# Gather stage of a two-layer gated block: three of four banks to ScalarE in half of the batches, weight loads issued by two engines

## The chip, the cores and the metric

The kernel runs on one NeuronCore of a Trainium2 chip. The metric is the device time of one execution in microseconds (us). The engines are TensorE (PE in the profile, its weight loads PEld), VectorE (DVE), ScalarE (ACT), GpSimd (POOL) and SyncE (SP). The DMA queue of an engine is written with a q behind it (SPq, ACTq). A difference under about 0.2% cannot be told from no change here.

## What is computed

The reference is a block of two layers over 8 sequences of 512 tokens with 512 features: attention over a short context, a feed-forward net of switched experts, a second attention and a second mixture of experts. The part that the change touches is the gather of the first experts. The 4096 tokens are cut into 128 groups of 32. In every group each of 128 experts (32 experts in 4 sets) picks the one token with the highest logit; the picked token goes through the expert's first weights, a bias and a ReLU:

```python
perm = (logits == jnp.max(logits, axis=-3, keepdims=True)).astype(x.dtype)
permuted = jnp.einsum('bntd,bntes->bnesd', grouped, perm)
inner = jax.nn.relu(jnp.einsum('bnesd,esdf->bnesf', permuted, W1) + b1)
result_permuted = jnp.einsum('bnesf,esdf->bnesd', inner, W2) + b2
```

## The kernel before

The program is a row of phases, each a block in which the five engines run their own instruction lists and meet at semaphores; the lists run in order, and nothing reorders them. The phases are `setup`, `heads_and_choose` (first attention, logits and picks), `groups_experts` (the switched experts), `attention_and_router` and `experts`. `groups_experts` calls `groups_inner` (gather and first weights) and then `groups_results` (second weights and scatter). The change lies wholly in `groups_inner`.

`groups_inner` runs over four **blocks** `c` of 128 features. In each block there are two halves.

*Gather.* Eight batches `b` of 512 tokens. VectorE normalises the four tiles of a batch into a ring `xn` of NX = 4 batches (`normalise`, line 783, four instructions for a batch). TensorE multiplies them by the picks (line 837): 16 matmuls for each batch, four for each of four groups `q` of 32 rows, and each `q` fills a PSUM bank of its own. There are eight banks, so two batches fit; batch `b` may start when the four banks of batch `b - 2` are empty. The banks are emptied into `rows` by copies of 128x512 numbers: ScalarE takes `q` 0 and 1 (line 769), VectorE takes `q` 2 and 3 (line 798). In batches 0 to 3 VectorE normalises batch `b + 4` right behind its two copies; batches 4 to 7 have no such work behind them. The normalised batches 0 to 3 of the next block are made in the second half of this one.

*First weights.* Eight sets `j` of 16 experts. For each set TensorE waits for the set's weights, runs 16 matmuls (line 848), and VectorE adds the result to `inner` (line 808). The weights `f_w` come from HBM as 32 loads of 256 KB, in pieces of 128 bytes, into a ring of WB = 4 sets (line 745). Load `n` may be issued when the matmuls of set `n - 4` are done (semaphore `s_w1`). So the first four sets of a block are loaded ahead, during the gather, and the last four are loaded while the matmuls run. SyncE issues all 32, in order, behind eight small bias loads.

Before the first block, TensorE turns the picks (line 818), ScalarE copies them out of PSUM (line 758), and the bias is turned as well (line 822). After the last block ScalarE applies the ReLU, set by set (line 773).

Of the kernel before, what the change touches and what calls it, by code (L numbers as in the profile page):

```python
# [21 lines left out]
ALU, ACT, AX = mybir.AluOpType, mybir.ActivationFunctionType, mybir.AxisListType  # L22

P = 128
B, S, D = 8, 512, 512
# [3 lines left out]
DC = D // P  # L29
# [675 lines left out]
SETS = 8  # L705
QPS = ES // 4 // SETS
NPS = 4 * QPS
WB = 4


def group_at(t, g):

    return GPT * TPB * (t // TPB) + TPB * g + t % TPB


def groups_inner(nc, k, a):

    QUADS, BANKS, NX = ES // 4, GPT, 4  # L720
    with ExitStack() as cx:
        sb = lambda n, s, d=F32: cx.enter_context(nc.sbuf_tensor("f_" + n, s, d))
        ps = lambda n, s: cx.enter_context(nc.psum_tensor("f_" + n, s, F32))
        sem = lambda n: nc.alloc_semaphore("f_" + n)
        rows = sb("rows", [P, ES, N])
        w = sb("w", [P, WB, NPS, F])
        xn = sb("xn", [P, NX, TPB, P])
        b1_n, b1 = sb("b1_n", [QUADS, P]), sb("b1", [P, QUADS])
        p_a = ps("p_a", [P, 2 * BANKS, 512])
        s_b, s_b1t, s_b1, s_in, s_w = sem("bias"), sem("b1_t"), sem("b1"), sem("inner"), [sem("w%d" % n) for n in range(WB)]  # L730
        s_xn, s_w1, s_w1e, s_relu = sem("xn"), sem("first"), sem("first_added"), sem("relu")
        s_pt, s_pick = sem("picks_turned"), sem("picks_copied")
        s_g, s_ge = [sem("gathered_%d" % q) for q in range(BANKS)], [sem("gathered_copied_%d" % q) for q in range(BANKS)]
        block = cx.enter_context(nc.Block())

        @block.sync
        def _(sp):
            for j in range(SETS):
                sp.dma_start(b1_n[4 * j:4 * j + 4, :].rearrange("a (q f) -> a q f", q=4),
                             a["L0_ffn_b1"][NPS * j:NPS * (j + 1), :].rearrange("(q a) f -> a q f", q=4)).then_inc(s_b, 16)  # L740
            for c in range(DC):
                for j in range(SETS):
                    if SETS * c + j >= WB:
                        sp.wait_ge(s_w1, SETS * c + j - WB + 1)
                    sp.dma_start(w[:, j % WB], a["L0_ffn_W1"][NPS * j:NPS * (j + 1), c * P:(c + 1) * P, :]
                                 .rearrange("e p f -> p e f")).then_inc(s_w[j % WB], 16)

        def gathered(eng, c, b, q):

            eng.wait_ge(s_g[q], B * c + b + 1)  # L750
            at = group_at(TPB * b, q)
            return rows[:, :, at:at + TPB], p_a[:, BANKS * (b % 2) + q, :].rearrange("p (e t) -> p e t", t=TPB)

        @block.scalar
        def _(act):
            for b in range(B):
                act.wait_ge(s_pt, b + 1)
                nc.scalar.activation(k.pick[:, TPB * b:TPB * (b + 1), :], p_a[:, b, :].rearrange("p (t e) -> p t e", t=TPB),
                                     ACT.Copy).then_inc(s_pick, 1)
                if b == 1:  # L760
                    act.wait_ge(s_b1t, 1)
                    nc.scalar.activation(b1[:], p_a[:, 0, 0:QUADS], ACT.Copy).then_inc(s_b1, 1)
            for c in range(DC):
                if c:
                    act.wait_ge(s_w1, SETS * c)
                for b in range(B):
                    for q in (0, 1):
                        to, src = gathered(act, c, b, q)
                        nc.scalar.activation(to, src, ACT.Copy).then_inc(s_ge[q], 1)
            for j in range(SETS):  # L770
                act.wait_ge(s_w1e, SETS * (DC - 1) + j + 1)
                part = k.inner[:, QPS * j:QPS * (j + 1), :]
                nc.scalar.activation(part, part, ACT.Relu).then_inc(s_relu, 1)

        @block.vector
        def _(v):
            def normalise(c, b):
                if B * c + b >= NX:
                    for q in range(BANKS):
                        v.wait_ge(s_g[q], B * c + b - NX + 1)  # L780
                for t in range(TPB):
                    tile = TPB * b + t
                    last = nc.vector.tensor_scalar(xn[:, b % NX, t, :], k.x[:, tile, c * P:(c + 1) * P], k.mean[:, tile:tile + 1],
                                                   k.rstd[:, tile:tile + 1], ALU.subtract, ALU.mult)
                last.then_inc(s_xn, 1)

            normalise(0, 0)
            v.wait_ge(s_b1, 1)
            nc.vector.tensor_copy(k.inner[:], b1[:].unsqueeze(2).broadcast_to([P, QUADS, N])).then_inc(s_in, 1)
            for b in range(1, NX):  # L790
                normalise(0, b)
            for c in range(DC):
                if c:
                    v.wait_ge(s_w1, SETS * c)
                for b in range(B):
                    for q in (2, 3):
                        to, src = gathered(v, c, b, q)
                        nc.vector.tensor_copy(to, src).then_inc(s_ge[q], 1)
                    if b + NX < B:
                        normalise(c, b + NX)  # L800
                if c == 0:
                    v.wait_ge(s_in, 1)
                for j in range(SETS):
                    if c + 1 < DC and j < NX:
                        normalise(c + 1, j)
                    v.wait_ge(s_w1, SETS * c + j + 1)
                    part = k.inner[:, QPS * j:QPS * (j + 1), :].rearrange("p a n -> p (a n)")
                    nc.vector.tensor_tensor(part, part, p_a[:, j, :], ALU.add).then_inc(s_w1e, 1)
                v.wait_ge(s_w1e, SETS * (c + 1))
            v.wait_ge(s_relu, SETS)  # L810

        @block.tensor
        def _(pe):
            mm = nc.tensor.matmul
            for b in range(B):
                for t in range(TPB):
                    tile = TPB * b + t
                    last = nc.tensor.transpose(p_a[:, b, t * ES:(t + 1) * ES], k.pick_t[:, tile * P:(tile + 1) * P], k.ident[:])
                last.then_inc(s_pt, 1)
            pe.wait_ge(s_b, 16 * SETS)  # L820
            pe.wait_ge(s_pick, 1)
            nc.tensor.transpose(p_a[:, 0, 0:QUADS], b1_n[:], k.ident[0:QUADS, 0:QUADS]).then_inc(s_b1t, 1)
            pe.wait_ge(s_b1, 1)
            for c in range(DC):
                for b in range(B):
                    pe.wait_ge(s_xn, B * c + b + 1)
                    if c == 0 and b < 2:
                        pe.wait_ge(s_pick, BANKS * (b + 1))
                    if b >= 2:
                        for q in range(BANKS):  # L830
                            pe.wait_ge(s_ge[q], B * c + b - 1)
                    elif c:
                        pe.wait_ge(s_w1e, SETS * (c - 1) + BANKS * (b + 1))
                    for t in range(TPB):
                        for q in range(BANKS):
                            r = slice(GRP * q, GRP * q + GRP)
                            last = mm(p_a[:, BANKS * (b % 2) + q, :].rearrange("p (e t) -> p e t", t=TPB)[:, :, t],
                                      xn[r, b % NX, t, :], k.pick[r, TPB * b + t, :], start=True, stop=True)
                            if t == TPB - 1:
                                last.then_inc(s_g[q], 1)  # L840
                for q in range(BANKS):
                    pe.wait_ge(s_ge[q], B * c + B)
                for j in range(SETS):
                    pe.wait_ge(s_w[j % WB], 16 * (SETS // WB * c + j // WB + 1))
                    for x in range(4):
                        for q in range(4):
                            r, e = slice(F * q, F * q + F), 4 * q + x
                            last = mm(p_a[r, j, x * N:(x + 1) * N], w[:, j % WB, e, :], rows[:, NPS * j + e, :],
                                      start=True, stop=True)
                    last.then_inc(s_w1, 1)  # L850
# [1362 lines left out]
```

## Time and profile before

| | us |
|---|---|
| three runs: median | 2992.4 |
| lowest and highest | 2990.34 and 2997.18 |
| the profiled execution, its own time | 2987.51 |
| its span, first to last instruction | 2985.8 |
| TensorE busy in the span | 2710.6 (91%) |
| VectorE busy | 1577.1 (53%) |
| ScalarE busy | 873.4 (29%) |
| mean granted TensorE clock, as a share of 2.4 GHz | 0.956 |

The profiled execution is 4.9 us under the median. The stage `groups_inner` lies between 447 and 571 us of the span. The page of the whole program says little on it, since the experts of the second layer, where TensorE is busy nearly all the time, fill most of the span; the rows further down are of this stage alone. A row of the timeline gives start, length, engine, line, operation, tiles and a count, and in brackets the idle time ahead of it with what ended it. On TensorE one matmul of the program on 32-bit data shows as two records, so a batch of 16 matmuls reads x32.

### The profile page before, as it was taken

How to read it: one execution, taken by the hardware profiler on the slowest of the kernel's cores; microseconds unless marked ns; L12 is line 12 of the kernel's file. 1: busy time of each engine (PE TensorE's matmuls, PEld its weight loads, DVE VectorE, ACT ScalarE, POOL GpSimd, SP SyncE). 2: the span in 40 equal slices, each digit the busy share in tenths (PEclk: the TensorE clock that was granted, in tenths of full speed). 3: DMA queues.
4: the chain of work that ended last, by engine and by line, in shares of the span. 5: the costliest groups of instructions: out<-in, count | busy, mean ns of one | idle time of the engine just before them, and what ended most of it. 6: DMA issues, size and time to landing. Idle time of an engine off the chain costs nothing.

```text
span 2985.8 us, 42029 instructions
## 1 busy us (share of the span) xinstructions
PE 2710.6 (91%) x16739; PEld 2191.0 (73%) x16739; DVE 1577.1 (53%) x2922; ACT 873.4 (29%) x1609; POOL 617.5 (21%) x764
## 2 busy tenths in 40 slices
PE   7999967689799849999999999999999999999990
PEld 5777746556454438888888888888888888888880
DVE  4566647645526576346346346346346346346356
ACT  3334323466414303123123123123123123123115
POOL 2111100000100031232232232232232232232112
PEclk9999988899889979999999999999999999999995
DMA  5000004422204413224223224224224124124146
GB/s 185 1 1 1 1 1 73 80 40 44 71 1 167 171 51 99 39 47 103 39 46 103 39 47 103 39 46 105 37 46 106 37 46 107 35 46 103 25 127 232
DMA packets 289882, 200.84 MB, mean 67 GB/s; under 512 B 156361, under 2 KB 223769, under 8 KB 289689
## 3 DMA queue, kind: packets, MB, share of 16 engines
q1 hardware_dynamic: 265637, 155.25, 18.4%
q0 software_dynamic: 21568, 41.97, 7.9%
q8 instruction: 133, 2.18, 0.3%
q10 hardware_dynamic: 2483, 0.95, 0.1%
q14 instruction: 61, 0.49, 0.1%
HBM read 143.04 MB, written 55.05 MB: 66 GB/s over the span
## 4 chain that ended last, share of the span: by engine, by line
PE 49%; DVE 7%; ACT 3%; issue 3%; DMA 1%; SPq 0%; POOL 0%; ACTq 0%; DVEq 0%; POOLq 0%
PE e_p_h L2097 8%; PE e_p_y L2114 8%; PE e_p_h L2099 8%; PE e_p_y L2116 8%; PE e_p_y L2115 8%; PE e_p_h L2098 8%; DVE e_w_tr L1940 1%; DVE e_w_l L1946 1%; DVE e_w_l L1947 1%; ACT e_hid L1890 1%; ACT e_w_h L1868 1%; DVE e_hid_h L1969 1%; ACT e_p_y L1920 1%; ACT e_p_y L1913 1%; DVE e_rows_tr L1953 1%
## 5 line engine op out<-in xcount | busy, mean ns | idle before, releaser
L2097 PE MATMUL e_p_h<-e_rows_h,e_w_h 128*128 128x384 f32 (+1 forms) x1536 | 545.7, 355 | 6.9 <-DVE e_rows_l L2065 5.7
L2099 PE MATMUL e_p_h<-e_rows_h,e_w_l 128*128 128x384 f32 (+1 forms) x1536 | 546.5, 356 | 0.0
L1969 DVE CAST e_hid_h<-e_hid 128x384 fp32r<-128x384 f32 (+1 forms) x384 | 148.8, 388 | 748.9 <-PE e_p_y L2116 541.1
L2098 PE MATMUL e_p_h<-e_rows_l,e_w_h 128*128 128x384 f32 (+1 forms) x1536 | 543.8, 354 | 0.0
L2114 PE MATMUL e_p_y<-e_w_h,e_hid_h 128*128 128x512 f32 x1280 | 506.6, 396 | 0.0
L2115 PE MATMUL e_p_y<-e_w_l,e_hid_h 128*128 128x512 f32 x1280 | 505.1, 395 | 0.0
L2116 PE MATMUL e_p_y<-e_w_h,e_hid_l 128*128 128x512 f32 x1280 | 505.1, 395 | 0.0
L1805 POOL DMA_INDIRECT e_got<-normed_rows,e_index x304 | 311.3, 1024 | 82.0 <-issue 77.4
L2097 PEld LDWEIGHTS e_p_h<-e_rows_h,e_w_h 128*128 128x128 f32 x1536 | 288.9, 188 | 42.8 <-issue 6.0
L1890 ACT ACTIVATE e_hid<-e_p_h,e_b_rest 128x384 f32<-128x384 f32 x256 | 147.5, 576 | 588.5 <-PE e_p_h L2099 489.1
L2098 PEld LDWEIGHTS e_p_h<-e_rows_l,e_w_h 128*128 128x128 f32 x1536 | 288.8, 188 | 31.1
L2099 PEld LDWEIGHTS e_p_h<-e_rows_h,e_w_l 128*128 128x128 f32 x1536 | 288.6, 188 | 20.2
L1800 POOL TENSOR_TENSOR e_pool_gap<-ones 128x1 f32<-128x1 f32 x184 | 48.6, 266 | 1212.1 <-DVE e_y L1987 812.6
L2116 PEld LDWEIGHTS e_p_y<-e_w_h,e_hid_l 128*128 128x128 f32 x1280 | 240.1, 188 | 59.8
L2115 PEld LDWEIGHTS e_p_y<-e_w_l,e_hid_h 128*128 128x128 f32 x1280 | 239.8, 187 | 47.5
L2114 PEld LDWEIGHTS e_p_y<-e_w_h,e_hid_h 128*128 128x128 f32 x1280 | 240.0, 188 | 44.9
L1971 DVE TENSOR_TENSOR e_hid_l<-e_hid,e_hid_h 128x384 fp32r<-128x384 f32 (+1 forms) x384 | 232.0, 604 | 13.3
L1868 ACT ACTIVATE e_w_h<-e_w_tr 128x512 fp32r<-128x512 f32 x128 | 81.2, 635 | 519.9 <-DVE e_w_tr L1940 519.9
L1940 DVE STREAM_TRANSPOSE e_w_tr<-e_w_raw 128x512 f32<-128x512 f32 x128 | 140.2, 1095 | 7.2 <-DMA e_w_raw<-in_L_ffn_fc_w 4.1
L1813 POOL DMA_INDIRECT sum_rows<-e_y,e_index_y x80 | 132.6, 1658 | 29.8 <-issue 29.8
L1890 ACT ACTIVATE e_hid<-e_p_h,e_b_first 128x512 f32<-128x512 f32 x128 | 86.3, 674 | 108.1 <-PE e_p_h L2099 97.5
L1868 ACT ACTIVATE e_rows_h<-e_rows_tr 128x512 fp32r<-128x512 f32 x76 | 48.0, 632 | 225.4 <-DVE e_rows_tr L1953 225.4
(301 smaller groups left out, 3553.3 us busy)
## 6 DMA issues: line engine op xcount, KB each, us to landing
e_w_raw<-in_L_ffn_fc_w SPq DMA_DIRECT2D x512, 64.0 KB, 2.2
e_w_raw<-in_L_ffn_fc_w SPq DMA_DIRECT2D x128, 256.0 KB, 2.8
x_resident<-in_x SPq DMA_DIRECT2D x8, 1024.0 KB, 12.4
f_w<-in_L_ffn_W SPq DMA_DIRECT2D x32, 256.0 KB, 4.0
s_w<-in_L_ffn_W SPq DMA_DIRECT2D x128, 64.0 KB, 2.3
x_rows<-x_resident SPq DMA_DIRECT2D x8, 1024.0 KB, 4.3
normed_rows<-c_area SPq DMA_DIRECT2D x8, 1024.0 KB, 4.4
sum_rows<-c_area SPq DMA_DIRECT2D x8, 1024.0 KB, 6.7
```

Source lines behind the costliest of these rows:

```text
L1805: g.indirect_dma_start(got[:, n % 2, q * P:(q + 1) * P], None, row_parts, bass.IndirectOffsetOnAxis(ap=index[:, q, col:col + 1], axis=0)). ...
L1868: copy = lambda out, src, s: nc.scalar.activation(out, src, ACT.Copy).then_inc(s, 1)
L1890: nc.scalar.activation(hid[:, 0:w], p_h[:, i % (LOOK + 1), 0:w], ACT.Silu, bias=(b1_rest if blk else b1_first)[:, c:c + 1]).then_inc(s_sil ...
L1940: nc.vector.transpose(w1_tr[:].rearrange("p (b q j) -> p q b j", b=DC, q=4), w1_raw[:, c % 2, :].rearrange("p (q i b) -> p q b i", q=4, b= ...
L1969: nc.vector.tensor_copy(hid_h[:, bank, 0:w], hid[:, 0:w]).then_inc(s_hh, 1)
L1971: nc.vector.tensor_tensor(hid_l[:, bank, 0:w], hid[:, 0:w], hid_h[:, bank, 0:w].bitcast(F32), ALU.subtract).then_inc(s_hl, 1)
L2097: mm(o, hi, rows_h[:, b, cols], start=b == 0, stop=False)
L2098: mm(o, hi, rows_l[:, b, cols], start=False, stop=False)
L2099: last = mm(o, lo, rows_h[:, b, cols], start=False, stop=b == DC - 1)
L2114: mm(o, hid_h[:, i % 2, cols], w2_h[:, c, :], start=c == 0, stop=False)
L2115: mm(o, hid_h[:, i % 2, cols], w2_l[:, c, :], start=False, stop=False)
L2116: last = mm(o, hid_l[:, i % 2, cols], w2_h[:, c, :], start=False, stop=c == HC - 1)
```

## The change

In batches 0 to 3 of each block, ScalarE now also empties bank `q` = 2; VectorE keeps `q` = 3 and its four normalise instructions. In batches 4 to 7 the split stays two and two. Copies of bank 2 by ScalarE count on a semaphore of their own (`s_ge2`), and TensorE waits on that one or on the old one according to the batch (`copied`).

The 32 weight loads keep their order and their waits, but even ones are issued by SyncE and odd ones by ScalarE. ScalarE issues loads 1 and 3 as its first work in the stage, and after the last copy of a block the odd loads 5, 7, 9 and 11 counted from the block's first set, each behind its wait on `s_w1`; the last of these waits for the block's last set.

```diff
+        def weights(eng, n):
+            c, j = n // SETS, n % SETS
+            if n >= WB:
+                eng.wait_ge(s_w1, n - WB + 1)
+            eng.dma_start(w[:, j % WB], a["L0_ffn_W1"][NPS * j:NPS * (j + 1), c * P:(c + 1) * P, :]
+                          .rearrange("e p f -> p e f")).then_inc(s_w[j % WB], 16)
...
-            for c in range(DC):
-                for j in range(SETS):
-                    if SETS * c + j >= WB:
-                        sp.wait_ge(s_w1, SETS * c + j - WB + 1)
-                    sp.dma_start(w[:, j % WB], a["L0_ffn_W1"][NPS * j:NPS * (j + 1), c * P:(c + 1) * P, :]
-                                 .rearrange("e p f -> p e f")).then_inc(s_w[j % WB], 16)
+            for n in range(0, SETS * DC, 2):
+                weights(sp, n)
+
+        def by_scalar(b):
+            return 3 if b + NX < B else 2
...
+            for n in range(1, WB, 2):
+                weights(act, n)
...
-                    for q in (0, 1):
+                    for q in range(by_scalar(b)):
                         to, src = gathered(act, c, b, q)
-                        nc.scalar.activation(to, src, ACT.Copy).then_inc(s_ge[q], 1)
+                        nc.scalar.activation(to, src, ACT.Copy).then_inc(s_ge2 if q == 2 else s_ge[q], 1)
+                for n in range(SETS * c + WB + 1, min(SETS * (c + 1) + WB, SETS * DC), 2):
+                    weights(act, n)
...
-                    for q in (2, 3):
+                    for q in range(by_scalar(b), BANKS):
...
+            def copied(q, c, b):
+                if q != 2:
+                    pe.wait_ge(s_ge[q], B * c + b + 1)
+                elif b < own:
+                    pe.wait_ge(s_ge2, own * c + b + 1)
+                else:
+                    pe.wait_ge(s_ge[q], NX * c + b - own + 1)
...
-                            pe.wait_ge(s_ge[q], B * c + b - 1)
+                            copied(q, c, b - 2)
...
-                    pe.wait_ge(s_ge[q], B * c + B)
+                    copied(q, c, B - 1)
```

Here `own` is `B - NX`, 4. VectorE in the gather of the second block, from its first copy on (`f_rows<-f_p_a` is a copy out of a bank, `f_xn<-x_resident` a normalise instruction); before:

```order
L798 COPY f_rows<-f_p_a 128x128x4 x2
L783 TENSOR_SCALAR f_xn<-x_resident,pick_mean,pick_rstd 128x128 x4
L798 COPY f_rows<-f_p_a 128x128x4 x2
L783 TENSOR_SCALAR f_xn<-x_resident,pick_mean,pick_rstd 128x128 x4
L798 COPY f_rows<-f_p_a 128x128x4 x2
L783 TENSOR_SCALAR f_xn<-x_resident,pick_mean,pick_rstd 128x128 x4
L798 COPY f_rows<-f_p_a 128x128x4 x2
L783 TENSOR_SCALAR f_xn<-x_resident,pick_mean,pick_rstd 128x128 x4
L798 COPY f_rows<-f_p_a 128x128x4 x8
```

The same stretch of VectorE in the changed kernel:

```order
L811 COPY f_rows<-f_p_a 128x128x4
L796 TENSOR_SCALAR f_xn<-x_resident,pick_mean,pick_rstd 128x128 x4
L811 COPY f_rows<-f_p_a 128x128x4
L796 TENSOR_SCALAR f_xn<-x_resident,pick_mean,pick_rstd 128x128 x4
L811 COPY f_rows<-f_p_a 128x128x4
L796 TENSOR_SCALAR f_xn<-x_resident,pick_mean,pick_rstd 128x128 x4
L811 COPY f_rows<-f_p_a 128x128x4
L796 TENSOR_SCALAR f_xn<-x_resident,pick_mean,pick_rstd 128x128 x4
L811 COPY f_rows<-f_p_a 128x128x4 x8
```

One copy has gone from ahead of each of the four normalise groups; the eight copies of the last four batches stand as they did.

ScalarE over the whole stage, as the difference of the two kernels (`pick` is the copy of the turned picks, `f_b` that of the bias, `f_w<-in_L_ffn_W` a weight load, `inner<-inner` the ReLU):

```order
-L758 ACTIVATE pick<-f_p_a 128x512 x2
-L762 ACTIVATE f_b<-f_p_a 128x32
-L758 ACTIVATE pick<-f_p_a 128x512 x6
-L769 ACTIVATE f_rows<-f_p_a 128x128x4 x64
-L773 ACTIVATE inner<-inner 128x512 x8
...
+L742 DMA f_w<-in_L_ffn_W 128x16x32 x2
+L769 ACTIVATE pick<-f_p_a 128x512 x2
+L773 ACTIVATE f_b<-f_p_a 128x32
+L769 ACTIVATE pick<-f_p_a 128x512 x6
+L780 ACTIVATE f_rows<-f_p_a 128x128x4 x20
+L742 DMA f_w<-in_L_ffn_W 128x16x32 x4
```

The 64 copies become 20 in each block, and between two blocks' copies ScalarE now issues four weight loads; two more stand ahead of its first copy of picks.

## Rows read from the trace of the kernel before

**Rows 1.** Windows: gather and first weights of blocks 0 to 3 in turn

```profile
core 0: us, PE busy (x) PEld busy (x) DVE busy (x) ACT busy (x) POOL busy (x), PEclk, DMA share, GB/s
456.79:475.28 18.49, 11.82 (x257) 10.30 (x257) 18.29 (x47) 10.39 (x20) 0.00 (x0) 0.82 0.13 21
475.28:486.57 11.29, 7.95 (x256) 6.68 (x257) 8.30 (x23) 0.00 (x0) 0.00 (x0) 1.00 0.80 126
486.57:503.68 17.11, 13.03 (x261) 11.65 (x257) 14.98 (x35) 8.58 (x16) 0.00 (x0) 0.70 0.28 44
503.68:514.73 11.05, 7.96 (x257) 6.68 (x257) 8.20 (x22) 0.00 (x0) 0.00 (x0) 1.00 0.82 129
514.73:531.62 16.89, 10.40 (x261) 9.43 (x258) 14.89 (x35) 8.58 (x16) 0.00 (x0) 0.90 0.28 44
531.62:541.91 10.29, 7.75 (x257) 6.74 (x257) 8.20 (x22) 0.00 (x0) 0.00 (x0) 1.00 0.86 136
541.91:558.86 16.95, 10.45 (x261) 9.48 (x258) 14.63 (x33) 8.58 (x16) 0.00 (x0) 0.90 0.29 45
558.86:571.05 12.19, 7.99 (x256) 6.68 (x256) 5.50 (x8) 4.42 (x7) 0.00 (x0) 1.00 0.56 89
```

**Rows 2.** Waits of TensorE over the stage: in all, times, longest (us)

```profile
PE f_p_a L837 <- DVE f_rows L798: 15.6, 16, 2.2
PE f_p_a L848 <- DMA f_w<-in_L_ffn_W: 12.3, 13, 2.4
```

**Rows 3.** Timeline of block 2's gather

```profile
514.73 2.15 PE L837 MATMUL f_p_a<-pick,f_xn 32*128 32x128 f32 x64
...
515.98 2.06 ACT L769 ACTIVATE f_rows<-f_p_a 128x512 f32<-128x512 f32 x4 [12.85 <-PE f_p_a L837]
516.10 1.29 DVE L798 COPY f_rows<-f_p_a 128x512 f32<-128x512 f32 x2 [0.55 <-PE f_p_a L837]
517.30 1.10 DVE L783 TENSOR_SCALAR f_xn<-x_resident,pick_mean,pick_rstd 128x128 f32<-128x128 f32 x4
517.53 1.17 PE L837 MATMUL f_p_a<-pick,f_xn 32*128 32x128 f32 x32 [0.66 <-DVE f_rows L798]
518.33 1.28 DVE L798 COPY f_rows<-f_p_a 128x512 f32<-128x512 f32 x2
...
519.75 1.17 PE L837 MATMUL f_p_a<-pick,f_xn 32*128 32x128 f32 x32 [1.04 <-DVE f_rows L798]
...
526.41 3.56 PE L837 MATMUL f_p_a<-pick,f_xn 32*128 32x128 f32 x64 [1.05 <-DVE f_rows L798]
...
530.07 1.29 DVE L798 COPY f_rows<-f_p_a 128x512 f32<-128x512 f32 x2 [0.21 <-PE f_p_a L837]
```

**Rows 4.** Timeline of TensorE in block 2's first weights

```profile
531.62 3.70 PE L848 MATMUL f_p_a<-f_rows,f_w 128*32 128x128 f32 x128 [1.64 <-DVE f_rows L798]
...
537.32 1.08 PE L848 MATMUL f_p_a<-f_rows,f_w 128*32 128x128 f32 x32 [0.30 <-DMA f_w<-in_L_ffn_W]
540.02 1.96 PE L848 MATMUL f_p_a<-f_rows,f_w 128*32 128x128 f32 x64 [1.62 <-DMA f_w<-in_L_ffn_W]
```

**Rows 5.** Timeline of TensorE in block 1's gather, at the lower clock

```profile
493.82 8.24 PE L837 MATMUL f_p_a<-pick,f_xn 32*128 32x128 f32 x128 [0.49 <-DVE f_rows L798]
```

**Rows 6.** The weight loads by source line: issue time (ns), time to landing

```profile
L745 SPq DMA_DIRECT2D f_w<-in_L_ffn_W x32: 367/1238/2650, 452.1 to 563.3; - x32
...
DMA to landing us min/median/max: 3.1/4.0/6.0
```

**Rows 7.** Windows (columns as in rows 1): lower clock, loads of 256 KB, peak, loads of 64 KB

```profile
492.05:502.29 10.24, 9.26 (x156) 8.16 (x148) 8.80 (x21) 4.58 (x9) 0.00 (x0) 0.50 0.01 2
505.75:511.75 6.00, 4.59 (x154) 3.78 (x148) 5.82 (x17) 0.00 (x0) 0.00 (x0) 1.00 1.12 177
506.50:507.00 0.50, 0.50 (x29) 0.50 (x24) 0.50 (x2) 0.00 (x0) 0.00 (x0) 1.00 1.39 218
640.00:642.50 2.50, 1.96 (x38) 1.43 (x36) 2.32 (x5) 2.12 (x8) 0.00 (x0) 1.00 0.80 125
```

More of the change, by code:

```diff
@@ L733, in groups_inner @@
         s_g, s_ge = [sem("gathered_%d" % q) for q in range(BANKS)], [sem("gathered_copied_%d" % q) for q in range(BANKS)]
+        s_ge2 = sem("gathered_copied_2_by_scalar")
         block = cx.enter_context(nc.Block())
+        def weights(eng, n):
[4 more added lines that the diff above has]
+                          .rearrange("e p f -> p e f")).then_inc(s_w[j % WB], 16)
         @block.sync
@@ L814, in _ @@
             mm = nc.tensor.matmul
+            own = B - NX
+            def copied(q, c, b):
[5 more added lines that the diff above has]
+                    pe.wait_ge(s_ge[q], NX * c + b - own + 1)
             for b in range(B):
```

## The prediction

> **What bounds the kernel now.** I read the stage first as windows: each of the four blocks has a gather of 17 to 18.5 us and a first-weights half of 10.3 to 12.2 us [rows 1]. In the gathers TensorE is busy 10.4 of 16.9 us (block 2) and ScalarE 8.6, while VectorE is busy 14.9; in the first-weights halves nothing is busy throughout, and TensorE's matmuls take 7.8 to 8 us of each. Then the waits of TensorE: 15.6 us for VectorE's copies in 16 places in the gather, and 12.3 us for weight loads in 13 places in the first-weights halves [rows 2]. Nothing of this stage overlaps its neighbours, so what it loses or gains is the kernel's.
>
> The timeline of block 2 shows why the gather waits [rows 3]. VectorE does two copies and four normalise instructions without a gap: it starts the first pair at 516.10, the normalise at 517.30 and the next pair at 518.33. So a copy costs 0.60 us of VectorE's time (1.20 for two), a normalise group 1.03, a batch 2.23. TensorE starts the third batch at 517.53, 0.14 us after the pair, and the fourth at 519.75, 2.22 us later, though a batch takes it only 1.17. ScalarE does four copies in 2.06 us, and one is 0.60 long, so its copies follow each other at 0.49 us. In these four batches VectorE sets the pace, and ScalarE is idle half the time. In the first-weights half the first four sets run in one piece (3.70 us), and the others wait for loads: 0.30 us, then 1.62, in block 2 [rows 4].
>
> **The third bank to ScalarE.** VectorE loses one copy of 0.60 us in each of 4 batches, in each of 4 blocks: 16 copies, 9.6 us, all on the path, provided that nothing else is late next. I walk block 2, in us from its gather's start (514.73) at the full clock.
>
> - VectorE's single copies start at 1.37, 3.00, 4.63 and 6.26 (0.60 and 1.03 in turn), and its normalising ends at 7.89 in place of 10.29 (1.37 and four times 2.23).
> - ScalarE's three copies take 0.98 and the last one's 0.60: 1.57 from start to end, 1.46 until the next batch can start. They run from 1.25 to 2.83, 2.71 to 4.29, 4.17 to 5.75, 5.63 to 7.21.
> - TensorE starts a batch 0.14 after the later of the two engines. The third batch starts at 2.97 (now 2.80: here ScalarE's third copy is late), the fourth at 4.43 (now 5.02), the next two at 5.89 and 7.35.
> - From batch 4 on the split is as before. VectorE copies batch 4 from 7.89, so batch 6 starts at 9.31 in place of 11.68, batch 7 at 10.51 to 11.68, its last two copies end at about 13.05, and the first set starts 0.26 later, at 13.3.
>
> What is late next is thus ScalarE in the first batches and VectorE's pairs at the end, and the shift of VectorE, 2.37 us, survives: 9.5 us in four blocks.
>
> The row of block 2 has 16.9 us, not 13.3 plus 2.4. The rest is TensorE's clock: the last two batches took 3.56 us against 2.15 for the first two [rows 3], and the granted clock was 0.90 over this gather, 0.70 over block 1's, 0.82 over block 0's [rows 1], that is, stretches at 1.2 GHz in each. There a batch takes 2.06 us (four in 8.24) [rows 5], just under the 2.23 of now, so that the stretch from 492.05 to 502.29 [rows 7] cost little where VectorE set the pace. In the changed kernel such a stretch would cost 0.4 to 0.6 us for each batch in it. On the other side TensorE would be busy 1.17 of some 1.6 us in place of 1.17 of 2.22, and would be nearly done 11.7 us in, where batch 6 of block 2 met the lower clock. I cannot say which: no fall at all would give back some 1.2 us (16.9 less 15.7) in each of blocks 1 to 3 (3.6 us more gain), long falls in all four gathers are a rival below. I take 0.
>
> **The loads issued in turn.** The four loads a block waits for are 1.05 MB; at the 177 GB/s of the window from 505.75 they take 5.9 us, at the peak of 218 GB/s, 4.8 [rows 7]. By these two rows the rate dips somewhere, most likely where one load follows the other in the queue. A second queue can fill such dips: at most 1.1 us in a block, 4.4 in all. An issue takes SyncE 0.37 us when nothing is ahead of it, 1.24 in the median [rows 6], so the second one is held up by the first, not by SyncE's own work. The other bound is a loss: with two queues at once two loads share the rate, both land when the later one did, and load 8 (for the next block) takes its share while load 7 is still awaited. Blocks 2 and 3 already do their last two sets together (1.96 us in one piece [rows 4]), so one set more in blocks 0 and 1 (0.9 each) and some 0.6 a block for the shared rate: 4.2 us lost. I take a gain of 1.0, nearer the middle, since the peaks show the engines at a steady limit for most of a load. The Trainium skill speaks against this half of the change: "DMA: Bandwidth & Descriptors", section "Issuing engines are not separate DMA queues", says that loads started by several engines run on the same DMA engines, interleave, and save only the time of the issue itself. By that the term would be 0 and the time 1.0 us later.
>
> ScalarE's own queue: behind the last copies of a block it stands idle until the next gather (12.85 us [rows 3]), so the loads cost it nothing there, except the last, whose wait ends with the block's last set, as the gather starts. Its first copy comes 1.25 us after that start. An issue of 0.37 us is hidden; one of 2.65, the longest [rows 6], would delay the copies 1.4 us at three block ends, 4.2 us. I take 0, as ScalarE's load before it went out two sets earlier. Loads 1 and 3 at the start of the stage come ahead of the copies of the picks, while TensorE still turns them; a delay of one or two issues is covered. In the last block the loads end before the ReLU's data is there. The added semaphore costs nothing: TensorE waits on four per batch as before.
>
> **Sum.** 9.5 + 1.0 = 10.5 us less. The profiled execution was 2987.5 us, so 2977.0 by its own measure; it lies 4.9 under the median of 2992.4, and the same gain from there gives 2982. I predict that.
>
> **Rivals.**
>
> - *Low clock in the gathers.* The clock falls early in each gather, as 5.5 us into block 1's. Then batches 4 to 7 take 2.06 each from about 5.9 on, and the first set starts at about 15.7: 1.2 to 1.4 us saved in a block, 5.2 in all with nothing from the loads: 2987. For it: all four gathers have such a stretch now. Against: a busier and shorter gather.
> - *The loads share and land in pairs*, 4.2 us lost: 9.5 − 4.2 gives 2987. For it: two queues are full at once, and a set can start only when its whole load is there. Against: the last two sets come together already in two blocks. The skill's same page, section "Queues, rings and completion order", has each DMA engine take turns between the queues that hold work, which is this case.
> - *The dips are filled and the clock holds*: 9.5 + 4.4 + 3.6, or 2975. For it: the peaks at 218 GB/s; against: load 8 fills the same dips.
> - *Slower: two mixed streams lower the rate.* In place: loads 4 to 7 of each block. Smaller loads of 64 KB moved at 125 GB/s [rows 7]; at that rate four sets take 8.4 us, 2.5 more in a block, 10 in all, and the gain is gone. Slower by more than 6 us it is from 107 GB/s down; at half the rate now (88 GB/s) the loads take 11.9 us, 24 us are lost, 3007. Against: the 64 KB loads are small because each is held up by its own start, which mixing does not add.
> - *The change only moves the wait*: ScalarE's three copies take VectorE's place. That needs 0.74 us for a copy (2.23 for three) where the row gives 0.49. Then nothing is gained: 2991.
>
> **How the numbers follow.** About 0.2%, 6 us, is what a measurement here can tell from no change, so faster begins under 2986.4. The forecast has 0.55, low clock 0.15, loads in pairs 0.13, dips and clock both 0.10, mixed streams 0.04, moved wait 0.03. Low clock and pairs lie on the edge, a third of each counts as faster: 0.53 + 0.10 + 0.10, 0.73; slower 0.04; same 0.23. The range is 2973 to 2990: below, the 2975 with the 2 us that the lowest run lay under its median; above, the 2987 with some 3 us of the scatter upward. It leaves out the two last cases and the tails.
>
> **What would show it.** In the changed profile VectorE should do one copy, then four normalise instructions, and repeat after 1.6 to 1.7 us in the first four batches; ScalarE three copies at 0.49; a gather should last 13.3 to 14.5 us, 12 to 15 us less in all four if the clock helps, 9 if not. TensorE's wait for the loads, 12.3 us, should come out at 8 to 13, and ScalarE's first copy in blocks 1 to 3 should still start about 1.25 us after TensorE. The prediction is wrong if the clock is at 0.5 for most of the gathers, if a copy of ScalarE takes over 0.6 when three follow each other, or if the loads' rate leaves the 177 to 218 GB/s.

## The result, and the profile after

| us | before | after |
|---|---|---|
| median of the runs | 2992.29 | 2970.34 |
| lowest and highest | 2990.34 and 2997.18 | 2966.26 and 2978.86 |
| profiled execution, its own time | 2987.51 | 2971.44 |
| its span | 2985.8 | 2969.7 |

The ratio is 0.9933, with a 95% interval of 0.9922 to 0.9943: 20 us faster, at least 17; the two medians lie 22 us apart. The forecast was 2982, the range 2973 to 2990; the time lies under the range.

The windows of the changed kernel, gather and first weights of blocks 0 to 3 in turn, with the columns of [rows 1]:

```profile
458.49:474.58 16.09, 10.49 (x256) 9.33 (x257) 15.89 (x43) 12.19 (x24) 0.00 (x0) 0.89 0.01 2
474.58:484.01 9.43, 7.96 (x256) 6.68 (x257) 8.21 (x23) 0.00 (x0) 0.00 (x0) 1.00 0.99 155
484.01:497.34 13.33, 9.26 (x261) 8.13 (x258) 12.40 (x31) 10.33 (x20) 0.00 (x0) 1.00 0.33 53
497.34:506.69 9.35, 7.75 (x257) 6.69 (x257) 8.20 (x22) 0.00 (x0) 0.00 (x0) 1.00 0.97 153
506.69:520.01 13.32, 9.19 (x260) 8.05 (x257) 12.40 (x31) 10.33 (x20) 0.00 (x0) 1.00 0.35 56
520.01:530.46 10.45, 7.96 (x257) 6.69 (x257) 8.21 (x23) 0.00 (x0) 0.00 (x0) 1.00 1.02 161
530.46:543.79 13.33, 9.24 (x261) 8.11 (x258) 12.15 (x29) 10.33 (x20) 0.00 (x0) 1.00 0.22 37
543.79:553.72 9.93, 7.95 (x256) 6.68 (x256) 5.50 (x8) 4.08 (x7) 0.00 (x0) 1.00 0.69 109
```

The four gathers come to 56.1 us in place of 69.4, the first-weights halves to 39.2 in place of 44.8. The stage is 19.0 us shorter; the spans differ by 16.1, because what lies ahead of the stage took 1.7 us more in this execution and what lies behind it 1.2 more. In blocks 1 to 3 the clock was granted in full throughout; in the kernel before, every gather had a stretch at half clock. (The second execution of each kernel, further down, shows smaller differences.)

The waits of TensorE over the stage (in all, times, longest), to be set beside [rows 2]:

```profile
PE f_p_a L860 <- ACT f_rows L780: 8.1, 17, 0.9
PE f_p_a L871 <- DVE f_rows L811: 6.5, 4, 1.6
PE f_p_a L871 <- DMA f_w<-in_L_ffn_W: 5.8, 5, 1.4
...
PE f_p_a L860 <- DVE f_rows L811: 2.1, 2, 1.6
```

ScalarE's copies now end the gather's waits, in places of at most 0.9 us, and the wait for weights has fallen from 12.3 to 5.8 us. The timeline of block 2's gather, the place walked in the prediction:

```profile
506.69 2.15 PE L860 MATMUL f_p_a<-pick,f_xn 32*128 32x128 f32 x64
...
507.94 7.07 ACT L780 ACTIVATE f_rows<-f_p_a 128x512 f32<-128x512 f32 x14 [11.15 <-PE f_p_a L860]
508.10 0.69 DVE L811 COPY f_rows<-f_p_a 128x512 f32<-128x512 f32 x1 [0.59 <-PE f_p_a L860]
508.71 1.11 DVE L796 TENSOR_SCALAR f_xn<-x_resident,pick_mean,pick_rstd 128x128 f32<-128x128 f32 x4
509.73 0.68 DVE L811 COPY f_rows<-f_p_a 128x512 f32<-128x512 f32 x1
509.77 1.17 PE L860 MATMUL f_p_a<-pick,f_xn 32*128 32x128 f32 x32 [0.94 <-ACT f_rows L780]
...
511.24 1.17 PE L860 MATMUL f_p_a<-pick,f_xn 32*128 32x128 f32 x32 [0.30 <-ACT f_rows L780]
...
516.03 2.37 PE L860 MATMUL f_p_a<-pick,f_xn 32*128 32x128 f32 x64 [0.62 <-ACT f_rows L780]
...
520.01 3.70 PE L871 MATMUL f_p_a<-f_rows,f_w 128*32 128x128 f32 x128 [1.62 <-DVE f_rows L811]
```

VectorE's copies are 1.63 us apart (508.10, 509.73), ScalarE does 14 copies in a row in 7.07 us, and the third batch of TensorE starts 3.08 us after the first, the fourth 4.55, the seventh 9.34, the first set 13.32.

The weight loads by source line, issue time in ns (least, median, most), and time to landing in us, to be set beside [rows 6]:

```profile
L742 ACTq DMA_DIRECT2D f_w<-in_L_ffn_W x16: 374/374/1234, 450.4 to 547.5; - x16
L742 SPq DMA_DIRECT2D f_w<-in_L_ffn_W x16: 367/369/1259, 453.7 to 546.7; - x16
...
DMA to landing us min/median/max: 3.0/4.0/4.6
```

The window in which block 1's four awaited loads move, in the changed kernel:

```profile
499.50:504.75 5.25, 3.79 (x134) 3.21 (x128) 5.25 (x16) 0.00 (x0) 0.00 (x0) 1.00 1.27 201
502.25:504.50 2.25, 2.00 (x68) 1.69 (x72) 2.25 (x7) 0.00 (x0) 0.00 (x0) 1.00 1.37 216
```

And the same in the kernel before, from the first piece on, with the last microsecond, in which the last set starts (at 513.72):

```profile
505.75:513.25 7.50, 4.87 (x156) 3.79 (x148) 6.51 (x18) 0.00 (x0) 0.00 (x0) 1.00 1.11 175
513.00:514.00 1.00, 0.28 (x12) 0.29 (x16) 0.00 (x0) 0.00 (x0) 0.00 (x0) 1.00 0.21 32
```

An issue takes 0.37 us in the median in place of 1.24, the longest landing is 4.6 us in place of 6.0, and the four loads move at 201 GB/s, near the peak for 2.25 us on end, where the rate before was 175, with a thin end at 32. (The window of 7.50 us before moved 1.31 MB, which is five loads: the next block's first load was issued at 509.6 and moved while the fourth awaited one was not yet complete.) TensorE's last four sets of block 1 then run with one wait ahead of them:

```profile
502.39 4.37 PE L871 MATMUL f_p_a<-f_rows,f_w 128*32 128x128 f32 x128 [1.35 <-DMA f_w<-in_L_ffn_W]
```

Before, the four sets of that block started at four separate times:

```profile
507.93 1.08 PE L848 MATMUL f_p_a<-f_rows,f_w 128*32 128x128 f32 x32 [0.55 <-DMA f_w<-in_L_ffn_W]
...
513.72 1.08 PE L848 MATMUL f_p_a<-f_rows,f_w 128*32 128x128 f32 x32 [1.69 <-DMA f_w<-in_L_ffn_W]
```

Counted from the start of the half (503.68 before, 497.34 after), the first of the four sets now starts later, 5.05 us in place of 4.25. What is gained is at the end: the last one started 10.04 us in, and now the whole half is over after 9.35.

### The profile page after: what moved, and what is told of

Same layout as the page of the kernel before. It is cut to its first block, busy times and chain, and to the rows that moved or that the text cites. A ratio compares the mean times of both kernels' runs of the same rounds, so it can differ in the third digit from the quotient of the medians.

```text
span 2969.7 us, 42029 instructions
## 1 busy us (share of the span) xinstructions
PE 2704.9 (91%) x16739; PEld 2185.3 (74%) x16739; DVE 1567.3 (53%) x2906; ACT 879.8 (30%) x1625; POOL 616.9 (21%) x764
## 4 chain that ended last, share of the span: by engine, by line
PE 50%; DVE 6%; ACT 3%; issue 3%; DMA 1%; SPq 0%; POOL 0%; ACTq 0%; DVEq 0%; POOLq 0%
PE e_p_h L2120 8%; PE e_p_y L2137 8%; PE e_p_h L2122 8%; PE e_p_y L2139 8%; PE e_p_y L2138 8%; PE e_p_h L2121 8%; DVE e_w_tr L1963 1%; DVE e_w_l L1969 1%; DVE e_w_l L1970 1%; ACT e_hid L1913 1%; ACT e_w_h L1891 1%; DVE e_hid_h L1992 1%; ACT e_p_y L1943 1%; ACT e_p_y L1936 1%; DVE e_rows_tr L1976 1%
## 5 line engine op out<-in xcount | busy, mean ns | idle before, releaser
L1994 DVE TENSOR_TENSOR e_hid_l<-e_hid,e_hid_h 128x384 fp32r<-128x384 f32 (+1 forms) x384 | 231.9, 604 | 13.3
## 6 DMA issues: line engine op xcount, KB each, us to landing
x_resident<-in_x SPq DMA_DIRECT2D x8, 1024.0 KB, 12.3
```

Source lines behind the costliest of these rows:

```text
L1994: nc.vector.tensor_tensor(hid_l[:, bank, 0:w], hid[:, 0:w], hid_h[:, bank, 0:w].bitcast(F32), ALU.subtract).then_inc(s_hl, 1)
```

## The experiments

The question was what each half of the change brings, and what the forecast had set at nought: the clock, and most of the loads.

**The bank alone.** From the changed kernel, all loads back to SyncE:

```diff
-            for n in range(0, SETS * DC, 2):
+            for n in range(SETS * DC):
                 weights(sp, n)
...
-            for n in range(1, WB, 2):
-                weights(act, n)
...
-                for n in range(SETS * c + WB + 1, min(SETS * (c + 1) + WB, SETS * DC), 2):
-                    weights(act, n)
```

> The third bank to ScalarE, all loads issued by SyncE as before. Theory: the bank alone shifts each gather by 2.37 us and also keeps TensorE at the full clock in blocks 1 to 3, so the gathers come to about 56 us in all as in the changed kernel (69.4 before), the first-weights halves stay near 44.8 us, TensorE waits about 12 us for loads, and the median is some 13 us under the kernel before, about 2979. Rival: the clock is held by the shorter load waits, not by the bank; then the stretches at half clock come back in the gathers, these come to 60 us, and the median is 9 us lower, about 2983.

Measured: 2982.0 us, ratio 0.9965 (0.9954 to 0.9977). The gathers came to 56.1 us (16.1 and three of 13.33), as in the changed kernel, the halves to 44.1; TensorE's wait for loads:

```profile
PE f_p_a L867 <- DMA f_w<-in_L_ffn_W: 11.7, 14, 2.3
```

So in this execution the bank gives all of the 13.4 us in the gathers, the full clock too, and next to nothing in the halves (0.7). In the profile the theory holds. The median's gain, 10.4, is less than its 13, and 2982 lies nearer the rival's 2983: the profiled execution, at 2976.8, is 5.2 us under the median, so the clock may have fallen in gathers of the others, which no profile shows.

**The loads alone.** From the changed kernel, two banks each:

```diff
-            return 3 if b + NX < B else 2
+            return 2
...
-                if q != 2:
-                    pe.wait_ge(s_ge[q], B * c + b + 1)
-                elif b < own:
-                    pe.wait_ge(s_ge2, own * c + b + 1)
-                else:
-                    pe.wait_ge(s_ge[q], NX * c + b - own + 1)
+                pe.wait_ge(s_ge[q], B * c + b + 1)
```

> Loads issued by SyncE and ScalarE in turn, two banks each as before. Theory: two queues fill the gaps where one load follows another; TensorE's wait for loads falls from 12.3 to about 6 us, the first-weights halves from 44.8 to 39, the gathers stay near 69 us with their stretches at half clock; median 5 to 6 us lower, about 2986.5. Rival: the loads are no faster and the shorter halves of the changed kernel follow from the earlier end of the gather; then the wait stays at 12 us and the median at 2992.

Measured: 2985.3 us, ratio 0.9977 (0.9965 to 0.9988). TensorE's waits:

```profile
PE f_p_a L855 <- DVE f_rows L811: 13.2, 14, 1.7
PE f_p_a L866 <- DMA f_w<-in_L_ffn_W: 6.8, 7, 1.7
```

The gathers stayed at 69.8 us, with a stretch at half clock in each, and the halves fell to 40.9. Block 2's, 11.3 us, lost part of it to such a stretch that reaches into it (its clock was 0.86); block 3's, 11.0, ran at the full clock and still waited for loads. The theory holds. By the medians the two halves of the change alone bring 10.4 and 7.1 us, 17.5 in sum, where the change brings 22; the intervals are too wide to make anything of the difference.

**Smaller loads in one queue, and in two.** In both, each load of 256 KB is cut into two of 128 KB, and a set waits for both. In the one, all are issued by SyncE, on top of the bank alone:

```diff
+            lo, hi = NPS // 2 * h, NPS // 2 * (h + 1)
-            eng.dma_start(w[:, j % WB], a["L0_ffn_W1"][NPS * j:NPS * (j + 1), c * P:(c + 1) * P, :]
+            eng.dma_start(w[:, j % WB, lo:hi], a["L0_ffn_W1"][NPS * j + lo:NPS * j + hi, c * P:(c + 1) * P, :]
...
+            for n in range(SETS * DC):
+                weights(sp, n, 0)
+                weights(sp, n, 1)
...
-                    pe.wait_ge(s_w[j % WB], 16 * (SETS // WB * c + j // WB + 1))
+                    pe.wait_ge(s_w[j % WB], 32 * (SETS // WB * c + j // WB + 1))
```

> The third bank to ScalarE, every load cut into two halves of 128 KB, all issued by SyncE. It tells two queues from smaller loads. Theory of the two queues: one queue leaves the same gaps whatever the size of the loads, TensorE waits 12 us or more for loads, the first-weights halves come to 44 to 46 us, the median to 2982 or more. Rival: two loads per set in one queue already keep the engines fed; then the halves come to 40 us and the median to 2976.

Measured: 2978.7 us, ratio 0.9968 (0.9955 to 0.9982), the halves 46.3 us (with a stretch at half clock in block 2's), TensorE's wait

```profile
PE f_p_a L869 <- DMA f_w<-in_L_ffn_W: 12.2, 14, 1.6
```

The wait came out as the two-queue theory says, the halves a little over its 46; the median lies 3 us under the 2982 it named, within the scatter of the bank alone. In the other kernel SyncE issues the first half of each set and ScalarE the second (`weights(sp, n, 0)` and `weights(act, n, 1)`, for every n).

> The changed kernel, with every load of 256 KB cut into two halves of 128 KB, one issued by SyncE and one by ScalarE, so that both queues work on the same set. Theory: what the second queue brings is that the next pieces are ready when a load ends, so that the rate stays at its peak; halves bring that too, the first-weights halves stay at 38 to 40 us in all, TensorE waits 5 to 6 us for loads, median within 3 us of the changed kernel, 2970. Rival: it is the turn of whole loads that helps (a load starts while its neighbour still runs, and they end one after the other); with halves each set is again one load at a time with a gap behind it, the wait goes back towards 12 us, and the median is 4 to 6 us above the changed kernel.

Measured: 2971.7 us, ratio 0.9931 (0.9917 to 0.9944), not told apart from the changed kernel. The halves were 41.7 us, with a stretch at half clock in the last (12.3 alone; the other three 29.4, where the changed kernel has 29.2).

```profile
PE f_p_a L872 <- DMA f_w<-in_L_ffn_W: 7.9, 9, 1.8
```

Over all profiled executions with a ring of four, TensorE waits 10.1 to 12.3 us for these loads where one engine issues them (six executions) and 5.8 to 8.5 where two do (four). So it is the second queue that shortens the wait, not the size of a load and not the turn of whole loads. Each engine has a queue of its own, so no run separates a second queue from a second engine's time for issuing.

**A busier TensorE.** The kernel before, with two tiles' matmuls run twice in the first four batches.

```diff
-                    for t in range(TPB):
+                    for t in (0, 1, 0, 1, 2, 3) if b + NX < B else range(TPB):
```

> The kernel before, with the matmuls of two of the four tiles run twice in batches 0 to 3 (the same result written twice), so that TensorE is busy about 1.75 of the 2.23 us that VectorE needs for a batch; nothing else is changed. It tells what lets the clock fall. Theory: the fall follows from how idle TensorE is; busier, it stays at the full clock in blocks 1 to 3, a gather takes about 15.7 us in place of 16.9 to 17.1, and the median is 3 to 4 us lower than the kernel before, about 2989, with more work done. Rival: the falls come at times of their own; then a batch takes over 3 us in them, the gathers are longer than before by 1 to 3 us each, and the median is 3 to 10 us higher.

Measured: 2992.0 us, ratio 1.0001 (0.9990 to 1.0012). Gathers of 17.4, 16.1 and 17.4 us in blocks 1 to 3; the clock fell in blocks 1 and 3, so neither expectation fits. The windows show when (block 1):

```profile
487.00:491.00 4.00, 2.80 (x90) 2.48 (x87) 4.00 (x12) 2.09 (x4) 0.00 (x0) 1.00 0.29 47
491.00:495.00 4.00, 1.96 (x61) 1.60 (x55) 4.00 (x11) 2.18 (x5) 0.00 (x0) 1.00 0.00 0
495.05:498.45 3.40, 3.40 (x64) 3.40 (x64) 2.29 (x4) 1.11 (x3) 0.00 (x0) 0.50 0.02 5
```

While the matmuls are doubled TensorE is busy 2.80 of 4.00 us at the full clock; behind them come batches 4 and 5, which VectorE still paces and which have no doubled matmuls, 1.96 of 4.00; then the clock is at half. Block 2 had the same 1.96 of 4.00 us (519.42 to 523.42) and kept the clock, so such a stretch stands ahead of a fall but does not always bring one. That left two readings: the idle stretch, or the 12 us since the gather's start, which the shorter gather of the changed kernel nearly escapes. The next run takes the idle stretch away and leaves the length:

```diff
-                    for t in range(TPB):
+                    for t in (0, 1, 0, 1, 2, 3):
```

> The kernel before with the matmuls of two of the four tiles run twice in all eight batches of each gather, not only in the first four. With the first four alone the clock fell at 495.0, after 4 us in which TensorE was busy 1.96 of 4.00 us. Theory: the fall follows a stretch in which TensorE is about half idle; with no such stretch the gathers of blocks 1 to 3 stay at the full clock, though they last 17 to 18 us. Rival: the falls come some 11 to 12 us into a gather whatever TensorE does, and the changed kernel escapes them because its gathers end first; then they come here too, and gathers last 19 us or more.

Measured, one execution: 2992.2 us, the gathers of blocks 1 to 3 at 16.72 us each, and no fall of the clock in the whole stage (two of the gathers):

```profile
486.14:502.86 16.72, 12.40 (x388) 11.43 (x385) 14.89 (x35) 8.69 (x16) 0.00 (x0) 1.00 0.29 46
514.06:530.78 16.72, 12.40 (x388) 11.43 (x385) 14.89 (x35) 8.68 (x16) 0.00 (x0) 1.00 0.29 46
```

Half as many matmuls again in a gather, and the gathers were no longer than the 16.9 to 17.1 us of the kernel before. So in this execution the length did not bring the fall, and with the half-idle stretch gone it did not come.

**What is left of the load wait.** The changed kernel with a ring of eight sets:

```diff
-    QUADS, BANKS, NX = ES // 4, GPT, 4
+    QUADS, BANKS, NX, WB = ES // 4, GPT, 4, 8
...
-        b1_n, b1 = sb("b1_n", [QUADS, P]), sb("b1", [P, QUADS])
+        b1_n, b1 = rows[0:QUADS, 0, :], sb("b1", [P, QUADS])
```

> The changed kernel with a ring of eight weight sets in place of four (the raw bias rows lie in a tile that is written later, to make room), so that a whole block's weights are loaded ahead. It prices what is left of the load wait. Theory: the 5.8 us that TensorE still waits for loads go, and the halves end at about 8 us each, 32 in all in place of 39; median 6 to 7 us under the changed kernel, about 2964. Rival: the halves are then held by VectorE, whose additions and normalising take 8.2 us of each, and by the loads for the next block, which come later; then it gains under 3 us.

Measured: 2970.0 us, ratio 0.9914 (0.9894 to 0.9933), not told apart from the changed kernel. TensorE no longer waited for weights at all, and the halves took 29.3 us in place of 39.2; but the gathers took 62.4 in place of 56.1. The timeline at the start of block 1's gather shows two reasons:

```profile
479.21 1.17 PE L860 MATMUL f_p_a<-pick,f_xn 32*128 32x128 f32 x32
479.34 2.47 ACTq L742 DMA_DIRECT2D f_w<-in_L_ffn_W  x1
481.21 0.69 DVE L811 COPY f_rows<-f_p_a 128x512 f32<-128x512 f32 x1
481.32 1.17 PE L860 MATMUL f_p_a<-pick,f_xn 32*128 32x128 f32 x32 [0.94 <-DVE inner L821]
...
481.92 3.04 ACT L780 ACTIVATE f_rows<-f_p_a 128x512 f32<-128x512 f32 x6 [10.37 <-issue]
```

ScalarE is held for 2.47 us by the issue of the last load, while its first bank is full at 480.4; and TensorE's second batch waits for VectorE's last additions. A third adds to them: in blocks 1 and 3 the clock fell in the gather (15.5 us each; block 2, without a fall, 14.8). To tell the first two apart, the same ring with the bank, and every load issued by SyncE (the diffs of the bank alone and of the ring together):

> The third bank to ScalarE, the ring of eight sets, and all loads issued by SyncE. With the ring of eight the gathers came out 6.3 us longer in all, and ScalarE's first copy in block 1 started 2.7 us after TensorE, behind a load issue of 2.47 us. Theory: that issue on ScalarE's queue is the cause; without it the gathers go back to 57 to 59 us (VectorE's additions still run about 1.5 us into each), the first-weights halves stay at 29 to 31, and the median is 4 to 6 us under the ring of eight, about 2965. Rival: VectorE's lag alone is the cause; then the gathers stay at 61 to 62 us and the median at 2970.

Measured: 2963.4 us, ratio 0.9912 (0.9896 to 0.9927); gathers 57.6 us, halves 30.9. In the timeline ScalarE starts 1.26 us after TensorE, and the second batch's wait for VectorE has stayed:

```profile
477.35 1.17 PE L856 MATMUL f_p_a<-pick,f_xn 32*128 32x128 f32 x32
478.61 1.57 ACT L778 ACTIVATE f_rows<-f_p_a 128x512 f32<-128x512 f32 x3 [8.92 <-PE f_p_a L856]
...
479.46 2.15 PE L856 MATMUL f_p_a<-pick,f_xn 32*128 32x128 f32 x64 [0.94 <-DVE inner L817]
```

Without the issues on ScalarE 4.8 of the 6.3 us are gone, as the theory said; part of that is the clock, which in blocks 1 to 3 fell in two of the gathers there, and here only at the very end of one, where it reached into block 1's half. Its median is 7 us under that of the changed kernel, but the runs were made apart and the two intervals of the ratio overlap, so that it beats the changed kernel is likely and not settled; that it beats the kernel before is settled.

**The two kernels once more,** unchanged, one execution each.

> The kernel before, unchanged, profiled once more. The medians of the two kernels lie 22 us apart, the two profiled executions 16.1, and their stages 19.0. Theory: the first profiled execution of the kernel before was a quick one for reasons outside the stage (its clock falls elsewhere); then a second one has its stage within 2 us of 114.3 and lies nearer the median, at 2990 to 2995. Rival: the stage itself varies by 3 us and more from run to run, and the 19.0 are partly chance.

> The changed kernel, unchanged, profiled once more. Theory: gathers of 13.3 us in blocks 1 to 3 without a fall of the clock, first-weights halves of 39 to 41 us in all, a stage within 2 us of 95.2. Rival: the full clock in the gathers was luck; then a fall shows in one or more of them, and the stage comes to 97 us or more.

Measured: the kernel before 2985.5 us, its stage 114.3 us as the first time; the changed kernel 2976.8, its stage 100.0 in place of 95.2. Here two stretches at half clock fell from 520 us on, the first into block 2's half (12.6 us in place of 10.4), the second into block 3's gather (13.9). The rival was right for the changed kernel: its stage varies by some 5 us, and with it the 19.0. For the kernel before, the stage as a whole came out the same, but by two differences that cancel: its gathers took 67.3 us in place of 69.4 and its halves 46.9 in place of 44.8; and this execution did not lie nearer the median. So the stages of the second pair are 14.3 us apart in place of 19.0: 10.7 in the gathers (13.4 in the first pair) and 3.6 in the halves (5.7). TensorE's wait for loads was 12.2 us in the one and 8.5 in the other, where the first pair had 12.3 and 5.8, and the longest landings hardly differ, 5.5 and 5.4 us. Two windows of the changed kernel, the 4 us ahead of the fall at 520.34 in this execution and the same place in the first one, where no fall followed:

```profile
516.34:520.34 4.00, 2.36 (x75) 2.04 (x75) 3.80 (x9) 2.52 (x5) 0.00 (x0) 1.00 0.02 4
516.01:520.01 4.00, 2.35 (x64) 2.04 (x65) 3.80 (x8) 2.64 (x5) 0.00 (x0) 1.00 0.01 4
```

## Why the prediction missed

The forecast was a gain of 10.5 us; the medians lie 22 apart, and the stages 19.0 and 14.3 in the two profiled pairs. Of the two terms in the sum, the 9.5 for the bank held; the 1.0 for the loads was too small, and so was the 0 for the clock.

**What bounds the stage** was read rightly: the bank alone takes 13.4 us out of the gathers and the loads alone act in the halves.

**The walk through block 2** came out nearly step by step: third batch at 3.08 (2.97 forecast), fourth at 4.55 (4.43), seventh at 9.34 (9.31), first set at 13.32 (13.3); ScalarE's 14 copies in 7.07 us, 0.50 apart. ScalarE's third copy is late in the first batches and VectorE's pairs at the end, as it said. The 9.5 us stand.

**The clock was set at 0, and that failed.** "I take 0" stood between 3.6 us of gain and a loss. The bank alone took 13.4 us out of the gathers, 3.9 more than the shift of 9.5; in the second pair the gathers gave 10.7, 1.2 more. The cause is where the clock falls. Where VectorE paces the batches TensorE is about half idle; in block 2 before, just ahead of the fall at 526.18:

```profile
518.00:526.00 8.00, 4.23 (x123) 3.55 (x116) 8.00 (x22) 3.95 (x9) 0.00 (x0) 1.00 0.08 13
```

In blocks 1 to 3 the clock fell during the gather in all 9 gathers that were profiled with two copies left to VectorE (the kernel before twice, the loads alone once), and in 2 of 3 with the matmuls doubled in half of the batches; with them doubled throughout it fell in none of 3, and with the third bank on ScalarE and a ring of four no fall began in any of 15 (the changed kernel twice, the bank alone, and the two runs with halved loads). TensorE is busy 9.2 of 13.3 us in the gather now; before it was 10.4 of 16.9, with 3.4 us at half clock in that. But the falls are not all gone: in 3 of these 15 blocks one came within 0.3 us of the start of the half behind the gather, as at 520.34 above, and the two windows there show that the same idleness brings a fall in one execution and none in another. Which it will be, no run shows. A fall can also cost nothing: in the second execution before, block 2's gather had one while VectorE set the pace, and took 15.68 us, what the prediction gave for no fall at all. The prediction named the busier TensorE as a reason and left it out of the sum; the term is 1.2 to 3.9 us by the two pairs.

**The loads were set at 1.0, and that was the larger miss**: 5.7 us in the halves of the first profiled pair, 3.6 in those of the second, 3.9 with the loads alone (falls of the clock in some halves are in these figures). Two steps of that term failed. The upper bound, 1.1 us a block, took the rate of a window of 6 us alone; but the wait goes on behind it. In block 1 the window ended at 511.75, and the last set started at 513.72; the rate just ahead of that was down to 32 GB/s and less, so a few late pieces held the set. With two queues block 1 gained 1.7 us. And the loss by sharing, which pulled the value down, did not come as a loss: in blocks 0 and 1 of the first execution the last four sets run in one piece behind a single wait, and in both pairs the halves were shorter in sum, though block 2's was not. The wait for loads, forecast at 8 to 13 us, came to 5.8, and to 8.5 in the second execution. The rule cited from the Trainium skill ("DMA: Bandwidth & Descriptors", "Issuing engines are not separate DMA queues"), by which a second issuing engine saves only issue time, gave a term of 0. The measurement decides against that 0: TensorE's wait for loads fell by 6.5 us in the first pair and by 3.7 in the second. That it is issue time which is saved may well be so, only it was not small: an issue took 1.24 us in the median and takes 0.37 now. In block 1 the four awaited loads were issued between 504.81 and 509.56, in 4.75 us; now it is between 498.47 and 501.65, in 3.18 us. The difference, 1.6 us, is about what the block gained. Block 0 has it alike (1.5 us sooner, 1.9 gained); block 2 has not (1.3 sooner, 0.2 lost), so the issue alone does not set the end.

The late pieces are not a matter of one queue alone, as with two block 2's last set still waited 1.36 us. In block 1 before, the trace shows an instruction fetch among the pieces of the loads, 1.09 us long, at 511.22, and behind it a rate that ends at 14 GB/s, a sixteenth of the peak, as if one of the 16 DMA engines were left working alone (the 3 us from 511 on, in 40 slices):

```profile
GB/s 217 218 433 188 196 203 191 162 120 116 114 133 142 169 181 181 191 210 212 212 210 215 213 213 212 161 147 138 74 27 15 14 14 14 14 14 12 14 14 14
q8 instruction: 1, 0.02, 2.3%
```

Such fetches stand in the halves of both kernels. That the fetch holds one engine's pieces back fits these rows; no run isolates it.

**ScalarE's own queue** cost nothing in the changed kernel (its first copy 1.25 us behind TensorE, as forecast, and 1.26 and 1.25 in blocks 1 and 3); the bound of 2.65 us for one issue is real, as the ring of eight showed with 2.47.

**The rivals.** What came is nearest to the third, the dips filled and the clock held, with 2975 and a chance of 0.10; in the second execution the clock held in part only. Low clock, pairs, mixed streams and the moved wait did not come.

**What remains.** The terms of the first profiled pair, 13.4 and 5.7, make 19.1, those of the second 14.3; the medians are 22 us apart, so 3 to 8 us of the gain are in neither term. The profiled executions of the kernel before, 2987.5 and 2985.5, lie under its median, and the granted clock over them was 0.956, where the median of 26 timed runs has 0.954. A mean lower by 0.002 means that 0.4% of the span, 12 us, more is spent at half clock. Since only profiled executions show where the clock falls, what part of this lies in the stage is open.

## What to carry over

A wait that one engine's pace puts on TensorE can cost twice: once as the wait, and again as a lower clock behind it; so when such a pace is raised, price the stretches at half clock in the rows and put them in the sum, as a range, since they move from one execution to the next: take a second profile before a difference of a few us is put down to a cause. Price a load's wait from its issue to the start of the matmuls that need it, in the trace, and not from a mean rate, because the last few pieces set the end. If a queue's issues take as long as the loads themselves (1.24 us, where 256 KB at the peak of 218 GB/s take 1.20), a second issuing queue or a deeper ring is worth a run, but keep the last issue off an engine that is about to be waited for.

## What the runs showed that was not expected

With the matmuls of half the tiles run twice throughout, a gather has half as many matmuls again and took 16.72 us, where the kernel before took 16.9 to 17.1 in one execution and 15.7 to 16.8 in the other: the added work cost about 1 us at most, and in the one execution that was profiled it kept the clock up. With two queues the four weight loads, in pieces of 128 bytes, moved at 201 GB/s, 216 over 2.25 us on end across the borders between loads; with one queue the rate was 175 over the whole stretch and came near that peak, 218, only between the borders. One load issue held ScalarE for 2.47 us, four times a copy of a bank.
